# The patch stage's second MLP layer by feature in split products, with the rounding on VectorE and the subtraction on GpSimd

**Profiler page.** The page is one execution under the profiler, slowest core; times in us unless marked ns, Lnnn a source line. Parts: engine busy times, 40 slices in busy tenths (PEclk is TensorE's granted clock), DMA queues, the critical chain, the costliest instruction groups (busy, mean ns, idle before and its releaser), DMA issues. The chain is left out here.

```text
span 1218.8 us, 27672 instructions
## 1 busy us (share of the span) xinstructions
PE 1122.5 (92%) x10028; PEld 931.6 (76%) x10028; DVE 696.6 (57%) x1634; ACT 589.1 (48%) x1121; POOL 407.2 (33%) x581
## 2 busy tenths in 40 slices
PE   6999999699998899977999998789699997999997
PEld 6999998678886899864555555565588886989997
DVE  3332233058886364443989997665388883454542
ACT  0333233258785344422666666564488773233231
POOL 2123111137775111122454452211277762010010
PEclk8999999779999899986999999689699998999999
DMA  9722412103231111110111111564132322132131
GB/s 253 226 91 99 147 58 84 39 27 106 89 97 48 46 44 47 52 40 16 38 39 27 39 30 36 182 202 151 29 93 83 107 67 67 42 92 66 53 80 40
DMA packets 107799, 96.57 MB, mean 79 GB/s; under 512 B 20918, under 2 KB 101369, under 8 KB 106682
## 3 DMA queue, kind: packets, MB, share of 16 engines
q1 hardware_dynamic: 101306, 89.02, 25.0%
q10 hardware_dynamic: 6400, 6.29, 1.5%
HBM read 54.26 MB, written 34.73 MB: 73 GB/s over the span
## 5 line engine op out<-in xcount | busy, mean ns | idle before, releaser
L1193 POOL TENSOR_TENSOR cos_probs<-cos_probs,cos_rtotal 128x384 f32<-128x384 f32 x64 | 53.2, 832 | 79.6 <-DVE cos_rtotal L1233 78.9
L212 PE MATMUL patch_ps_patch<-front_patch_w,patch_raw 128*128 128x192 f32 x384 | 67.8, 335 | 9.9 <-DMA patch_raw<-in_patches 9.6
L212 PEld LDWEIGHTS patch_ps_patch<-front_patch_w,patch_raw 128*128 128x128 f32 x384 | 64.5, 196 | 10.9 <-DMA patch_raw<-in_patches 8.3
L212 PE MATMUL last_ps_f<-weights_fc,last_hT 128*128 128x192 f32 x384 | 67.0, 328 | 0.8 <-ACT last_hT L1899 0.8
L1379 ACT ACTIVATE mlp_hT<-mlp_ps_h,weights_ff_b 128x512 f32<-128x512 f32 x48 | 33.1, 689 | 68.1 <-PE mlp_ps_h L245 68.1
L212 PEld LDWEIGHTS last_ps_f<-weights_fc,last_hT 128*128 128x128 f32 x384 | 62.2, 190 | 2.6 <-ACT last_hT L1899 1.7
L212 PE MATMUL mlp_ps_f<-weights_ff,mlp_hT 128*128 128x192 f32 x384 | 63.9, 327 | 0.0
L429 PE MATMUL patch_ps_y<-weights_ff,patch_hT 128*128 128x192 f32 x384 | 63.7, 326 | 0.0
L543 DVE SCALAR_TENSOR_TENSOR patch_yT<-patch_ps_h,front_ff_col,patch_yT 128x512 fp32r<-128x512 f32 x8 | 6.0, 751 | 100.5 <-ACT patch_yT L465 100.5
L429 PEld LDWEIGHTS patch_ps_y<-weights_ff,patch_hT 128*128 128x128 f32 x384 | 62.8, 190 | 0.7
L212 PEld LDWEIGHTS mlp_ps_f<-weights_ff,mlp_hT 128*128 128x128 f32 x384 | 62.2, 190 | 0.3 <-ACT mlp_hT L1379 0.2
(11 more groups left out here) (275 smaller groups left out, 3112.8 us busy)
## 6 DMA issues: line engine op xcount, KB each, us to landing
patch_raw<-in_patches SPq DMA_DIRECT2D x8, 1536.0 KB, 7.5
scratch_y<-patch_yT ACTq DMA_DIRECT2D x16, 384.0 KB, 3.2
weights_part_xs<-scratch_y SPq DMA_DIRECT2D x16, 384.0 KB, 3.5
scratch_zn<-router_znT SPq DMA_DIRECT2D x16, 384.0 KB, 3.4
weights_part_xs<-scratch_zn SPq DMA_DIRECT2D x16, 384.0 KB, 3.5
ffn_res<-scratch_zb SPq DMA_DIRECT2D x16, 200.0 KB, 2.6
scratch_x<-patch_x SPq DMA_DIRECT2D x8, 384.0 KB, 3.1
tok_res<-scratch_x SPq DMA_DIRECT2D x16, 192.0 KB, 2.8
```

Source lines behind the costliest of these rows:

```text
L212: last = pe.matmul(out, a, b, start=(n == 0), stop=(n == len(lhs) - 1))
L1193: pool.tensor_tensor(probs[:, ring, :, :], probs[:, ring, :, :], rtotal[:, ring % 2, :].unsqueeze(2).to_broadcast([P, HH, SEQ]), ALU.mult) ...
```

**Old kernel.**

- median of 3 runs: 1219.61 us (1216.39 to 1219.75)
- profiled execution: 1220.56 us, span 1218.8 us
- PE busy: 1122.5 us (92%)
- DVE, ACT, POOL busy: 696.6, 589.1, 407.2 us
- patch stage: about the first 226 us of the span
- PE busy and granted clock, 70.0 to 94.3 us: 24.30 of 24.30 us, 1.00
- PE busy and granted clock, 119.1 to 143.9 us: 24.80 of 24.80 us, 1.00

**Reference program.**

```python
x = einsum('bchpwq,dcpq->bhwd', patches, patch_w) + patch_b   # 768 -> 192 per token
x = layernorm(x, ln_g, ln_b)
x = x + sinusoidal_pe(N, D)
identity = x
x = gelu(x @ ff1_w + ff1_b) @ ff2_w + ff2_b                    # 192 -> 768 -> 192
x = sparse_attn(x)                                             # windows of 64 tokens
x = x + identity
...                                                            # a second MLP, cosine attention,
...                                                            # a routed attention and MLP block
```

**Patch.** The second layer is computed by feature. GELU writes a chunk of 128 hidden features x 512 tokens into a ring of three; VectorE rounds it (`hT_high`), GpSimd subtracts the rounded from the exact chunk (`hT_low`). TensorE multiplies the weights' rounded and rest parts with `hT_high` and the rounded part with `hT_low`: five matmuls of 512 columns a chunk, into one bank for features 0 to 127 and one for the other 64 (the rounded and the rest weights side by side, their halves added afterwards). The copies `y` and the transposes go. The second layer's weights are split once in turn 0. The norm runs in place in `xr`, and raw weights are staged in buffers used later. VectorE's and GpSimd's new work comes ahead of the norm's last steps in a turn.

```diff
-    packed("ff", front, "ff1", "tok_ff1_w", MLP)
...
+def staged_packed(w, which, ins, key, stage):
+
+    plan = [(stage[:, 0, :], ins[key][0:P, :])] + [(stage[span(a, REST), 1, :], ins[key][P:DIM, :]) for a in range(2)]
+    w["plan"][which] += plan
+    w["counts"][which] += 16 * len(plan)
+    return stage
+
+
+def staged_chunks(w, which, source, stage):
...
...
+def split_pair(dve, raw, pair, steps, n=0):
+
+    dve.tensor_copy(pair[:, :, 0, :], raw).then_inc(steps, 1)
+    dve.wait_ge(steps, n + 1)
+    return dve.tensor_tensor(pair[:, :, 1, :], raw, pair[:, :, 0, :].bitcast(F32), ALU.subtract)
...
-        posb = mem.sb("posb", [P, DIM])
-        xn = mem.sb("xn", [P, TILES, DIM])
-        xg = mem.sb("xg", [P, TILES, DIM])
         x1 = mem.sb("x1", [P, TILES, DIM])
         xT = mem.sb("xT", [P, 3, GROUP], F32R)
-        hT = mem.sb("hT", [P, KM, GROUP])
-        y = mem.sb("y", [P, TILES, DIM])
+        hT = mem.sb("hT", [P, HRING, GROUP])
+        hT_high = mem.sb("hT_high", [P, KM, GROUP], F32R)
+        hT_low = mem.sb("hT_low", [P, KM, GROUP], F32R)
+        y_rest = mem.sb("y_rest", [P, GROUP])
+        ff2_rest = mem.sb("ff2_rest", [P, KM, 2, REST], F32R)
         yT = mem.sb("yT", [P, 3, GROUP], F32R)
...
+        ff1_raw = staged_packed(w, "ff", ins, "tok_ff1_w", hT[:, :, :].rearrange("p k n -> p (k n)").rearrange("p (a n) -> p a n", a=2))
+        ff2_raw = [staged_chunks(w, "ff", ins["tok_ff2_w"][0:TILES * P, :], w["group_x"][:, :, :]),
+                   staged_chunks(w, "ff", ins["tok_ff2_w"][TILES * P:MLP, :],
+                                 y_rest[:, 0:(KM - TILES) * DIM].rearrange("p (k n) -> p k n", n=DIM))]
...
-                            wait(pe, y_ready, 2 * (i - 1))
+                            wait(pe, gelued, KM * (i - 1))
                             keep_warm(pe, idle, ps_h[0], 14)
                         wait(pe, weight_split, 1)
                         wait(pe, xt_ready, 2 * i)
                         for k in range(KM):
-
-                            if k < 2:
-                                wait(pe, y_ready, 2 * (i - 1))
-                            else:
-                                wait(pe, gelued, KM * (i - 1) + k - 1)
+                            wait(pe, gelued, KM * (i - 1) + k - 1)
                             packed_layer(pe, ps_h[k % 2][:, :], w["ff1_high"], w["ff1_low"], xT, span(k, P)).then_inc(hidden, 1)
-                        for t in range(TILES):
-
-                            wait(pe, y_copied, TILES * (i - 1) + t - 1)
-                            for k in range(KM):
-                                if t == 0:
-                                    wait(pe, gelued, KM * (i - 1) + k + 1)
-                                last = pe.matmul(ps_y[t % 2][:, 0:DIM], hT[:, k, span(t, P)], w["ff2"][:, k, :],
-                                                 start=(k == 0), stop=(k == KM - 1))
-                            last.then_inc(y_summed, 1)
-                        for t in range(TILES):
-                            wait(pe, y_copied, TILES * (i - 1) + t + 1)
+
+                        pe.wait_ge(ff2_split, 3)
+                        wait(pe, y_ready, 2 * (i - 1))
+                        pair = w["ff2_pair"]
+
+                        def low_products(k):
+                            wait(pe, h_low, KM * (i - 1) + k + 1)
                             for c in range(2):
-
-                                last = pe.transpose(ps_h[c][:, span(t, P)], y[:, t, feature_cols(c)], w["ident"][:, :])
-                        last.then_inc(y_turned, 1)
+                                cols = pair[:, k, 0, 0:P] if c == 0 else ff2_rest[:, k, :, :].rearrange("p a n -> p (a n)")
+                                last = pe.matmul(ps_y[c][:, :], cols, hT_low[:, k, :], start=False, stop=(k == KM - 1))
+                            return last
+
+                        for k in range(KM):
+                            pe.wait_ge(h_high, KM * (i - 1) + k + 1)
+                            for a in range(2):
+                                pe.matmul(ps_y[0][:, :], pair[:, k, a, 0:P], hT_high[:, k, :], start=(k == 0 and a == 0), stop=False)
+                            pe.matmul(ps_y[1][:, :], ff2_rest[:, k, :, :].rearrange("p a n -> p (a n)"), hT_high[:, k, :], start=(k == 0), stop=False)
+                            if k > 0:
+                                low_products(k - 1)
+                        low_products(KM - 1).then_inc(y_mm, 1)
...
+                            wait(act, h_low, KM * (i - 1) + k + 1 - HRING)
+                            act.activation(hT[:, k % HRING, :], ps_h[k % 2][:, :], ACT.Gelu_apprx_tanh,
                                            bias=w["ff1_b"][:, k:k + 1]).then_inc(gelued, 1)
-                        for t in range(TILES):
-                            wait(act, y_summed, TILES * (i - 1) + t + 1)
-
-                            wait(act, y_turned, i - 1)
-                            act.activation(y[:, t, :], ps_y[t % 2][:, 0:DIM], ACT.Copy).then_inc(y_copied, 1)
-                        for c in range(2):
-                            wait(act, y_turned, i)
-
-                            wait(act, y_stored, 32 * (i - 1))
-                            rows, at = (slice(0, P), 0) if c == 0 else (slice(REST, P), 2)
-                            act.activation(yT[rows, at, :], ps_h[c][rows, :], ACT.Identity,
-                                           bias=w["ff2_col"][rows, c:c + 1]).then_inc(y_high, 1)
+                        act.wait_ge(y_mm, i)
+                        wait(act, y_stored, 32 * (i - 1))
+                        act.activation(y_rest[REST:P, :], ps_y[1][0:REST, :], ACT.Identity,
+                                       bias=w["ff2_col"][0:REST, 1:2]).then_inc(rest_moved, 1)
+                        act.activation(yT[:, 0, :], ps_y[0][:, :], ACT.Identity, bias=w["ff2_col"][:, 0:1]).then_inc(y_high, 1)
+                        act.wait_ge(rest_summed, i)
+                        act.activation(yT[REST:P, 2, :], y_rest[REST:P, :], ACT.Copy).then_inc(y_high, 1)
...
+                            pool.wait_ge(h_high, KM * (i - 1) + k + 1)
+                            pool.tensor_tensor(hT_low[:, k, :], hT[:, k % HRING, :], hT_high[:, k, :].bitcast(F32),
+                                               ALU.subtract).then_inc(h_low, 1)
+                    if active(0):
                         for t in range(TILES):
                             wait(pool, normed, TILES * i + t + 1)
-                            pool.tensor_tensor(xg[:, t, :], xn[:, t, :], w["ln_g"][:, :], ALU.mult).then_inc(gained, 1)
+                            pool.tensor_tensor(xr[:, t, :], xr[:, t, :], w["ln_g"][:, :], ALU.mult).then_inc(gained, 1)
 
                         wait(pool, x1_stored, 16 * i)
                         wait(pool, turned, 2 * i)
                         for t in range(TILES):
                             wait(pool, gained, TILES * i + t + 1)
-                            pool.tensor_tensor(x1[:, t, :], xg[:, t, :], posb[:, :], ALU.add).then_inc(placed, 1)
+                            pool.tensor_tensor(x1[:, t, :], xr[:, t, :], w["pe"][:, :], ALU.add).then_inc(placed, 1)
...
-                    wait(dve, normed, TILES * i)
+                    wait(dve, placed, TILES * i)
...
+                    if active(1):
+                        wait(dve, y_mm, i - 1)
+                        for k in range(KM):
+                            wait(dve, gelued, KM * (i - 1) + k + 1)
+                            dve.tensor_copy(hT_high[:, k, :], hT[:, k % HRING, :]).then_inc(h_high, 1)
+                    if active(0):
                         wait(dve, rooted, i + 1)
-
-                        wait(dve, gained, TILES * i)
                         for t in range(TILES):
-                            dve.tensor_scalar(xn[:, t, :], xr[:, t, :], mv[:, t, 0:1], rstd[:, t:t + 1],
+                            dve.tensor_scalar(xr[:, t, :], xr[:, t, :], mv[:, t, 0:1], rstd[:, t:t + 1],
                                               ALU.subtract, ALU.mult).then_inc(normed, 1)
                     if isinstance(i, int) and i == 0:
                         dve.wait_ge(w["done"]["ff"], w["counts"]["ff"])
-                        split_weights(dve, w["ff1"], w["ff1_high"], w["ff1_low"], weight_step).then_inc(weight_split, 1)
+                        split_weights(dve, ff1_raw, w["ff1_high"], w["ff1_low"], weight_step).then_inc(weight_split, 1)
+                        for n, chunks in enumerate((slice(0, TILES), slice(TILES, KM))):
+                            split_pair(dve, ff2_raw[n], w["ff2_pair"][:, chunks, :, :], ff2_step, n).then_inc(ff2_split, 1)
+                        dve.wait_ge(ff2_split, 2)
+                        dve.tensor_copy(ff2_rest[:, :, :, :], w["ff2_pair"][:, :, :, P:DIM].bitcast(F32)).then_inc(ff2_split, 1)
                     if isinstance(i, int) and i == GROUPS:
                         dve.wait_ge(w["done"]["tok"], w["counts"]["tok"])
```

(52 more changed lines are left out.)

**Estimate beforehand.** TensorE, working back to back, was taken to bound the patch stage at 24.8 us a turn. Gains of 6 x 2.26 + 1.6 = 15.2 us led to 1204.5 us, range 1200 to 1212.

**Outcome.** Change in run time: -0.96%.

The kernel takes 1205.96 us (median of 4 runs, 1204.46 to 1208.56) against 1218.29 us of the kernel before in the same runs: ratio 0.9904, 95% interval 0.9882 to 0.9926. The profiled execution has a span of 1203.3 us, granted TensorE clock 0.952.

The account below looks back on a forecast made before the run.

Parts of the forecast that it names:

- The main cause: Patch stage: TensorE is the limit, back to back 24.8 us a turn; 30 matmuls replace the second layer and its transposes.
- the gain of a turn: Second layer on TensorE: 9.2 us becomes 6.95 us, so a steady turn gets 2.26 us shorter, in six turns.
- the last two turns: Last two patch turns: transposes stood beside a ScalarE and VectorE chain that stays, one more hop; about 0.8 us each.
- Hidden work: Patch turns: VectorE's roundings, about 0.45 us, may block GpSimd; six subtractions take 9 us, some 1.5 us ahead of the last product.
- The margin: Patch turns: the normalised tile appears about 9 us later than before, but a little before its transposes need it.
- the way to the other side: Patch turns: a subtraction over 2.3 us makes TensorE wait about 3 us a turn; about 1225 us; chance of slower 0.07.

**Why the prediction was right, and which terms were mis-sized.**

**The main cause stands.** The forecast was that TensorE sets the patch stage's turn and that the second layer's stretch on it shrinks. It measured so: before, 24 float32 products of 192 columns and eight transposes held it for 8.67 us (70.20 to 78.87) or, in a turn like that at 94.55, for 8.99 us; after, 30 split matmuls of 0.23 us hold it for 6.88 us. Six turns went from 147.09 to 135.49 us, 11.60 us of the 13.02 us by which the patch stage is shorter. With 12 of the 30 matmuls and the subtractions left out, a turn lost another 2.76 us and the kernel took 1180.38 us: each matmul there is on the path at its full price. The time, 1205.96 us, lies 1.5 us above the 1204.5 us that were forecast. Part of that closeness is luck: the gain was put at 15.2 us and the medians of the same runs differ by 12.3 us, but the kernel before was 1.3 us faster there (1218.29 us) than the 1219.61 us that the forecast started from.

**Mis-sized: the gain of a turn.** The forecast took 9.2 us for the old second layer with its transposes and 6.95 us for the 30 new matmuls, so 2.26 us for each of six turns; the mean was 11.60 / 6 = 1.93 us. The 6.95 us was right (6.88 us). The 9.2 us was read from one turn (it is 8.99 us there between TensorE's matmuls) and counted from a weight load that ran beside the last matmul of the first layer. In two of the six turns of the kernel before, TensorE lost 0.3 us between the transposes and the patch tiles, with nothing that the profile shows to wait for, and 0.1 us more in those tiles. Both lie where the program's loop over pairs of turns goes round; whether that is the cause wasn't tried. The turn read was one of these two. They took 24.8 us and three of the others about 24.35 us; the length of all six should have been divided by six.

**Mis-sized: the last two turns.** They were put at 0.8 us each. The last one gave 1.08 us and the one before it 0.28 us. In that one the second layer gave 0.92 us, but the finish behind it became 0.66 us longer: from the second layer's end to the next first layer, 7.21 us before (200.62 to 207.83) and 7.87 us after (188.05 to 195.92). ScalarE issues two stores there before it copies out the next turned rows, and their issuing took 2.13 us instead of 1.25 us; the first line is of the kernel before, the second of the kernel after:

```profile
204.19 1.25 ACTq L469 DMA_DIRECT2D scratch_y<-patch_yT  x2
...
191.40 2.13 ACTq L493 DMA_DIRECT2D scratch_y<-patch_yT  x2
```

They took 1.25 us again with the subtractions left out, where this finish was 6.98 us, and 1.30 us with the 12 matmuls left out too, where it was 7.05 us. So the hop that was added doesn't by itself make it longer. Why the stores took longer in the one trace stays open.

**Hidden work: right, with the other engine paying.** The forecast had VectorE's rounding block GpSimd and make a subtraction 1.5 us long. It was 1.39 us on average, and VectorE paid more: a rounding took 0.84 us where 0.45 us was assumed, and the norm's steps 0.94 us instead of 0.51 us. With the subtractions left out, roundings and norm steps took 0.43 and 0.51 us, 32.8 us less VectorE time in all; the kernel took 1205.93 us, and six turns 135.36 us against 135.49. In "SBUF — State Buffer", section "Who interferes with whom", the Trainium skill says of the port pair that GpSimd shares with VectorE's copies and casts in their two-port mode: "Whoever issues first gets the shared pair for the whole instruction", and the other is blocked until then. By that rule a rounding that meets a subtraction waits for its end, and the trace agrees: such a rounding was recorded at 0.91 us and ended 0.28 us after the subtraction did, a little sooner than a whole rounding of 0.43 us behind it would.

**The margin.** The forecast had the tile placed "a little before" it is needed, and the way to the other side was a subtraction over 2.3 us long. GpSimd has the tile ready 1.8 us early. With one more subtraction on GpSimd in each turn the kernel took 1208.6 us, and its patch stage 2.7 us more; with three more, TensorE waited 2.46 us a turn, its clock fell after four of the six waits, and the kernel took 1233.82 us. So the mechanism by which the change could have lost exists, and starts less than 2 us away.

**The transposes alone don't give the gain.** That the gain is their going alone was tested by computing the layer by feature in plain float32: 1245.68 us, slower than before. On TensorE the split products gave 0.92 us a turn (7.80 to 6.88) and the transposes about 0.9 us, plus 0.4 us in two of the six turns. So about half of the gain is the transposes' going, but plain float32 by feature can't have it, since it takes 12.25 us. Split products by token, with the transposes kept, weren't run.

**What to carry to other kernels.**

Where TensorE works back to back, compare the forms of a product by their measured time per matmul, transposes included, and take the old cost from the length of several turns, not from one. Work that moved to GpSimd and VectorE together slowed both here: give each the time it takes beside the other, then look for the wait that has the least margin, because a wait of 2.5 us cost up to 1.7 us more through the clock. The last two turns, where TensorE waits for a chain of other engines, gave back less (0.28 and 1.08 us) than a steady one (1.93 us).

**What the runs showed of the hardware.**

- A plain float32 matmul of 512 columns took 1.02 us, 1.99 ns a column, and one of 192 columns 0.325 us (7.80 us for 24), 1.69 ns a column. With 64 output features it took 1.00 us, with 128 up to 1.06 us. The cause of the difference per column wasn't tried.
- After waits of 2.46 us TensorE's granted clock fell to 1.2 GHz (0.50 from 116 to 118 us) for part of the next work in four of six turns, which made 4.7 us of it 6.4 us; in the other two it stayed at 2.4 GHz. In "TensorE: Matmul & The Clock Gate", section "What's actually happening", the Trainium skill has the clock gated by how busy the array has been, with 1.2 and 2.4 GHz as the two levels; these turns agree on the two levels, and the same wait was followed by a fall in four of them and by none in two.
- A rounding of 128x512 took 0.43 us alone and 0.84 us on average in the kernel with GpSimd's subtractions, which read the same memory. The shortest subtraction took 1.29 us and the average one 1.39 us, where a 96x512 product had taken 1.035 us.
- In the seven traced executions the first turn's second layer began between 45.67 and 49.50 us, later where a patch load arrived later (25.05 us in the first case, 28.56 us in the second). The stages behind the patch stage, whose code is the same, took 974.8 to 987.4 us.
